# A graph layer on one core: layer norm shared out anew between ScalarE and VectorE, the edge table stored on another queue

## The diff under test

The two large stores of `comb_dram` are issued by SyncE behind the loads of x instead of by ScalarE. Of the first two slices ScalarE now writes `x - mean` to `h_sb`, tile by tile, and squares it from there, one operation for each slice; it scales nothing. VectorE normalizes all four slices, two ahead of `match(0)` and two behind it. The sum of slice 0 moves ahead of `take_rows`, the last slice's subtraction ahead of `count_below(0)`, and the splits of h go behind the first and third batches of one-hots instead of the second and fourth.

```diff
+                sp.wait_ge(comb_made, 2)
+                for rows in row_groups:
+                    sp.dma_start(comb_dram[0:E, :].rearrange("(p e) w -> p (e w)", p=ROWP)[rows, :],
+                                 comb_sb[rows, :].bitcast(i32)).then_inc(comb_out, 16)
...
-                act.wait_ge(comb_made, 2)
-                for rows in row_groups:
-                    act.dma_start(comb_dram[0:E, :].rearrange("(p e) w -> p (e w)", p=ROWP)[rows, :],
-                                  comb_sb[rows, :].bitcast(i32)).then_inc(comb_out, 16)
-                for s in range(ACT_SLICES):
-                    act.wait_ge(mean_made, s + 1)
-                    for t in range(CUTS[s], CUTS[s + 1]):
-                        last = nc.scalar.activation(sq_sb[:, t, :], x_sb[:, t, :], ACT.Square, bias=mean[:, t:t + 1])
-                    last.then_inc(squared, 1)
-                for s in range(ACT_SLICES, SLICES):
+                for s in range(SLICES):
                     at = slice(CUTS[s], CUTS[s + 1])
-                    act.wait_ge(mean_sub, s - ACT_SLICES + 1)
+                    if s < ACT_SLICES:
+                        act.wait_ge(mean_made, s + 1)
+                        for t in range(CUTS[s], CUTS[s + 1]):
+                            last = nc.scalar.activation(h_sb[:, t, :], x_sb[:, t, :], ACT.Identity, bias=mean[:, t:t + 1])
+                        last.then_inc(centered, 1)
+                        act.wait_ge(centered, s + 1)
+                    else:
+                        act.wait_ge(mean_sub, s - ACT_SLICES + 1)
                     nc.scalar.activation(sq_sb[:, at, :], h_sb[:, at, :], ACT.Square).then_inc(squared, 1)
...
-                def scale():
-                    act.wait_ge(scale_made, 1)
-                    for s in range(ACT_SLICES):
-                        for t in range(CUTS[s], CUTS[s + 1]):
-                            last = nc.scalar.activation(h_sb[:, t, :], x_sb[:, t, :], ACT.Relu,
-                                                        bias=shift[:, t:t + 1], scale=rstd[:, t:t + 1])
-                        last.then_inc(h_scaled, 1)
...
                 take_codes(0)
-                scale()
+                take_part(0)
...
                         if j == 0 and u == 2:
-                            take_part(0)
-                        if j == 0 and u == 5:
                             take_part(1)
...
                 pack_src()
+                sum_features(0)
                 take_rows()
-                for s in range(ACT_SLICES):
-                    find_mean(s).then_inc(mean_made, 1)
-                for s in range(ACT_SLICES, SLICES - 1):
+                negative_mean(0).then_inc(mean_made, 1)
+                sum_features(1)
+                negative_mean(1).then_inc(mean_made, 1)
+                for s in range(ACT_SLICES, SLICES):
                     subtract_mean(s)
+                variance(0)
                 count_below(0)
                 set_pointers(0)
-                subtract_mean(SLICES - 1)
-                for s in range(SLICES):
+                for s in range(1, SLICES):
                     variance(s)
                 count_below(1)
                 set_pointers(1)
+                reciprocal_root()
+                normalize(0, ACT_SLICES)
                 match(0)
-                normalize()
+                normalize(ACT_SLICES, SLICES)
                 dve.wait_ge(const_made, 3)
                 for j in range(DTS):
                     for b in range(batches_of(j)):
                         hots(j, b)
-                        if j == 0 and b == 1:
+                        if j == 0 and b == 0:
                             rest_of_h()
-                        if j == 0 and b == 3:
+                        if j == 0 and b == 2:
                             rest_of_rest()
```

More of the change, by code:

```diff
@@ L170, in build_gnn_layer @@
         mean = sb("mean", [P, NT])
-        shift = sb("shift", [P, NT])
         var = sb("var", [P, NT])
@@ L230, in build_gnn_layer @@
         first_made, rows_found, rows_made_idx = sem("first_made"), sem("rows_found"), sem("rows_made_idx")
[L231 to L234, removed]
+        mean_made, centered, mean_sub, squared, var_made, std_made = (
+            sem("mean_made"), sem("centered"), sem("mean_sub"), sem("squared"), sem("var_made"), sem("std_made"))
+        h_made, h_out, part_made, rest_made = sem("h_made"), sem("h_out"), sem("part_made"), sem("rest_made")
         rest_in_parts = sem("rest_in_parts")
@@ L341, in _ @@
                                      dst[E - 1:E].rearrange("(p e) -> p e", e=1)).then_inc(next_in, 16)
-                        sp.wait_ge(h_made, SLICES - ACT_SLICES)
-                        sp.wait_ge(h_scaled, ACT_SLICES)
+                        sp.wait_ge(h_made, SLICES)
                         sp.dma_start(h_dram.rearrange("(t p) f -> p t f", p=P), h_sb[:, :, :]).then_inc(h_out, 16)
@@ L374, in root @@
                                          scale=1.0 / F).then_inc(std_made, 1)
-                def scale():
-                    act.wait_ge(scale_made, 1)
-                    for s in range(ACT_SLICES):
-                        for t in range(CUTS[s], CUTS[s + 1]):
-                            last = nc.scalar.activation(h_sb[:, t, :], x_sb[:, t, :], ACT.Relu,
-                                                        bias=shift[:, t:t + 1], scale=rstd[:, t:t + 1])
-                        last.then_inc(h_scaled, 1)
                 def take_part(part):
                     if part == 0:
-                        act.wait_ge(h_made, SLICES - ACT_SLICES)
-                        act.wait_ge(h_scaled, ACT_SLICES)
+                        act.wait_ge(h_made, SLICES)
                         nc.scalar.copy(h_parts[:, :, 0, :], tops(h_sb)).then_inc(part_made, 1)
@@ L555, in add_bias @@
                     tiles = slice(2 * f, 2 * f + tiles_in(f))
+                    pool.wait_ge(centered, ACT_SLICES)
                     pool.wait_ge(mean_sub, SLICES - ACT_SLICES)
-                    pool.wait_ge(h_scaled, ACT_SLICES)
                     pool.wait_ge(w_in, 80)
@@ L596, in per_node, with sum_features @@
                     return bc(ap[:, CUTS[s]:CUTS[s + 1]].rearrange("p (t o) -> p t o", o=1), [P, count, F])
-                def find_mean(s):
+                def sum_features(s):
                     at = slice(CUTS[s], CUTS[s + 1])
@@ L601, in find_mean, with negative_mean @@
                     chain(nc.vector.tensor_reduce(mean[:, at], x_sb[:, at, :], AX.X, ALU.add))
+                def negative_mean(s):
+                    at = slice(CUTS[s], CUTS[s + 1])
                     return nc.vector.tensor_scalar(mean[:, at], mean[:, at], -1.0 / F, None, ALU.mult)
@@ L605, in subtract_mean @@
                     at = slice(CUTS[s], CUTS[s + 1])
-                    chain(find_mean(s))
+                    sum_features(s)
+                    chain(negative_mean(s))
                     nc.vector.tensor_tensor(h_sb[:, at, :], x_sb[:, at, :], per_node(mean, s),
@@ L613, in variance, with reciprocal_root, normalize @@
                     nc.vector.tensor_reduce(var[:, at], sq_sb[:, at, :], AX.X, ALU.add).then_inc(var_made, 1)
-                def normalize():
+                def reciprocal_root():
                     dve.wait_ge(std_made, 1)
                     chain(nc.vector.reciprocal(rstd[:, :], std[:, :]))
-                    by_act = slice(0, CUTS[ACT_SLICES])
-                    nc.vector.tensor_tensor(shift[:, by_act], mean[:, by_act], rstd[:, by_act], ALU.mult).then_inc(scale_made, 1)
-                    for s in range(ACT_SLICES, SLICES):
+                def normalize(first, last):
+                    for s in range(first, last):
                         part = h_sb[:, CUTS[s]:CUTS[s + 1], :]
@@ L671, in rest_of_h @@
                 def rest_of_h():
-                    dve.wait_ge(h_made, SLICES - ACT_SLICES)
-                    dve.wait_ge(h_scaled, ACT_SLICES)
+                    dve.wait_ge(h_made, SLICES)
                     nc.vector.tensor_tensor(rest_sb, h_sb[:, :, :], tops(h_sb), ALU.subtract).then_inc(rest_made, 1)
```

## The computation

```
h = maximum(layernorm(x), 0)                     # x: 6250 x 64, f32
msg = h[src] + edge_attr                         # 206250 edges, dst sorted
agg = segment_sum(msg, dst, num_segments=6250)
out = x + (relu(agg @ W1 + b1) @ W2 + b2)
```

## Where the time went without the edit

| | before |
|---|---|
| median of the runs | 523.81 us |
| profiled execution | 524.75 us, span 523.0 us |
| TensorE busy | 463.2 us (89%) |
| VectorE busy | 434.3 us (83%) |
| ScalarE busy | 385.9 us (74%) |
| GpSimd busy | 330.8 us (63%) |
| chain that ended last | TensorE 87%, VectorE 7%, issue 3%, DMA 2% |
| mean granted TensorE clock | 0.994 |

### Its profile

How to read it: one execution, slowest core, us unless ns; L and a number is a source line. 1 busy time by engine, 2 the same in 40 slices (tenths; PEclk the granted TensorE clock), 3 DMA queues, 4 the chain that set the end, 5 groups by cost and what they waited for, 6 DMA issues and landing times.

```text
span 523.0 us, 28262 instructions
## 1 busy us (share of the span) xinstructions
PE 463.2 (89%) x12541; PEld 407.2 (78%) x12541; DVE 434.3 (83%) x527; ACT 385.9 (74%) x525; POOL 330.8 (63%) x226
## 2 busy tenths in 40 slices
PE   1014889799999999999999999999999999999994
PEld 1013678688888888888888888888898888888883
DVE  4789899677988988898898889889888987969550
ACT  2679878576878787787778778878787877877720
POOL 5587986465596687668668667866966875216000
PEclk9999999899999999999999999999999999999998
DMA  9676048645554645555574565456456545544300
GB/s 204 191 211 190 13 113 219 164 129 144 163 138 133 174 132 142 157 151 143 131 187 124 150 157 152 133 137 179 131 140 164 139 137 158 141 141 112 99 3 10
DMA packets 142767, 73.70 MB, mean 141 GB/s; under 512 B 26780, under 2 KB 140686, under 8 KB 142518
## 3 DMA queue, kind: packets, MB, share of 16 engines
q1 hardware_dynamic: 139241, 65.32, 46.4%
q0 software_dynamic: 3168, 4.90, 3.8%
q10 hardware_dynamic: 234, 1.65, 0.8%
HBM read 66.98 MB, written 4.86 MB: 137 GB/s over the span
## 4 chain that ended last, share of the span: by engine, by line
PE 87%; DVE 7%; issue 3%; DMA 2%; POOL 0%; ACT 0%; SPq 0%; DVEq 0%
PE sum_ps L883 26%; PE sum_ps L905 21%; PE count_ps L870 18%; PE sum_ps L891 13%; PE sum_ps L920 3%; PE sum_ps L927 3%; DVE lo_hot L712 1%; PE sum_ps L855 1%; DMA dst_sb<-in_dst 1%; DMA g<-in_dst,row_i 1%; DVE hi_hot L712 1%; DVE counts L637 1%; DVE var L613 1%; DVE counts L674 1%; DVE h_parts L678 1%
## 5 line engine op out<-in xcount | busy, mean ns | idle before, releaser
L432 ACT CAST counts<-count_ps 128x882 bf16<-128x882 f32 (+2 forms) x369 | 327.0, 972 | 59.4 <-PE count_ps L870 58.3
L712 DVE TENSOR_TENSOR lo_hot<-lo_table,codes 128x3328 bf16<-128x3328 bf16 (+3 forms) x123 | 232.5, 1890 | 47.9 <-PE count_ps L870 45.9
L539 POOL DMA_INDIRECT ell<-comb_rows,ell_idx x50 | 135.6, 2713 | 103.3 <-DVE ell_idx L684 74.2
L883 PE MATMUL sum_ps<-counts,h_parts 128*128 128x256 bf16 (+1 forms) x1225 | 145.4, 272 | 0.1
L870 PE MATMUL count_ps<-hi_hot,lo_hot 64*128 64x49 bf16 x6256 | 115.8, 183 | 24.4 <-DVE hi_hot L712 9.0
L870 PEld LDWEIGHTS count_ps<-hi_hot,lo_hot 64*128 64x128 bf16 x6256 | 98.2, 94 | 47.7 <-issue 33.1
L883 PEld LDWEIGHTS sum_ps<-counts,h_parts 128*128 128x128 bf16 x1225 | 114.3, 98 | 18.4 <-issue 0.4
L905 PE MATMUL sum_ps<-e_hot,edges 128*64 128x24 f32 x3528 | 112.4, 217 | 0.2 <-issue 0.2
L905 PEld LDWEIGHTS sum_ps<-e_hot,edges 128*64 128x64 f32 x3528 | 107.1, 138 | 3.0 <-issue 0.3
L712 DVE TENSOR_TENSOR hi_hot<-hi_table,codes 128x1300 bf16<-128x1300 bf16 (+3 forms) x123 | 102.0, 829 | 0.0
L519 POOL DMA_INDIRECT g<-in_dst,row_i x49 | 87.1, 1778 | 21.2 <-issue 11.1
(11 more groups left out here) (110 smaller groups left out, 191.5 us busy)
## 6 DMA issues: line engine op xcount, KB each, us to landing
edges<-in_edge_attr SPq DMA_DIRECT2D x294, 192.0 KB
h_rows<-h_sb SPq DMA_DIRECT2D x1, 1568.0 KB, 10.0
x_sb<-in_x SPq DMA_DIRECT2D x4, 384.0 KB, 10.1
out<-o_sb SPq DMA_DIRECT2D x24, 64.0 KB
comb_rows<-counts ACTq DMA_DIRECT2D x1, 1443.8 KB
dst_rows<-in_dst SPq DMA_DIRECT2D x49, 18.0 KB
ell<-comb_rows,ell_idx POOLq DMA_INDIRECT x50
g<-in_dst,row_i POOLq DMA_INDIRECT x49
```

Source lines behind the costliest of these rows:

```text
L432: nc.scalar.copy(counts[j % 2][:, :, 0:2 * half].rearrange("p s (h i) -> p h s i", h=2)[:, :, :, first + a:first + b], count_ps[u % 3][:, ...
L539: nc.gpsimd.indirect_dma_start(out=ell[j % 2][0:rows, h, :, :].rearrange("p s w -> p (s w)"), out_offset=None, in_=comb_dram[:, :], in_off ...
L712: return nc.vector.tensor_tensor(out_ap.rearrange("p i (a t) -> p i a t", t=2), bc(table_ap.rearrange("p (o a t) -> p o a t", o=1, t=2), [ ...
L883: nc.tensor.matmul(sum_ps[m % 2][:, 0:cols], parts[:, s, 0:2 * F], counts[m % 2][:, s, 0:cols], start=(s == 0), stop=False, skip_group_che ...
```

## A guess before measuring

TensorE ends nearly every wait from about 57 us, its second-tile counts' start (56.10 us) being set by VectorE. Gains 1.43 + 0.5 = 1.9 us: 523.8 - 1.9 = 521.9, taken as 522.0 us; range 520.8 to 524.6 us.

## On the chip

The kernel now needs 0.93% more time.

| | before | after |
|---|---|---|
| median, runs of one job | 524.1 us (10 runs) | 528.84 us (10 runs) |
| lowest and highest | 522.51 to 526.58 | 526.37 to 537.96 |
| ratio after to before | | 1.0093, 95% interval 1.0063 to 1.0124 |
| profiled execution | 524.75 us, span 523.0 | 534.92 us, span 533.2 |
| mean granted TensorE clock, profiled | 0.994 | 0.975 |

The change made the kernel slower by 0.9%.

A forecast was written before the change was run, and what follows sets the result against it.

The forecast's parts named there:

- Scaling leaves ScalarE, so VectorE's idle 1.43 us before the split of h goes: Before VectorE's split of h: ScalarE no longer scales 24 tiles (8.06 us), so VectorE's 1.43 us wait for them goes.
- The last slice's subtraction falls into the wait for the first gather, a net head start of 0.5 us: VectorE's 2.46 us gather wait absorbs 2.2 us of fourth-slice work; normalizing adds 1.89, a dropped product saves 0.18: net 0.5.
- The sum of 1.9 us at TensorE's counts: At the second destination tile's first counts, 56.10 us before: 1.43 + 0.5 = 1.9 us gained, reaching the kernel's end.
- The store is free: Edge table store queued behind x starts about 1 us later but is needed only at 23.2 us: counted 0.
- I think that it ends at a pause of VectorE, which moves with the gain: GpSimd's gather of the third tile's slots, hanging 16.11 us before, ends at a VectorE pause, so the gain survives.
- The way to the other side, a hung gather that gives 525.4 us: Third tile's slot gather, issued 1.6 us later, hangs as long again; third match 1.6 us late; slower by over 0.2%: 0.17.

## Review

### Why the prediction was wrong

The forecast was 522.0 us and a gain; measured were 528.84 us, against 524.1 us for the kernel before in the same job. The main cause: VectorE's one-hots began while GpSimd was still issuing a gather and then ran without a pause, and GpSimd fell 10 us behind. Its late gathers came out one behind another at 60 us, in the middle of the product; beside them TensorE had holes of 1.9 us in all, and then ran at 1.2 GHz. Holding VectorE's one-hots back until GpSimd was through, 3.4 us later than in the changed kernel, brought the time to 1.0021 of the kernel before (1.0 to 1.0043). Making only the fourth step's row gathers late in the kernel before, and with them what stands behind them in GpSimd's queue, raised it to 1.0143 (1.0079 to 1.0207). In a second job the changed kernel, with a wait that held nothing, took 1.005 of the kernel before (1.0016 to 1.0084), so the size of the loss is less sure than its sign. That GpSimd's lateness makes the loss is shown by the hold and by the late rows; how a late gather reaches TensorE is read from the traces and was not tested.

- **Scaling leaves ScalarE, so VectorE's idle 1.43 us before the split of h goes: held.** The split follows the first one-hots directly.
- **The last slice's subtraction falls into the wait for the first gather, a net head start of 0.5 us: held in the number, by luck.** The first one-hots start at 30.84 instead of 31.32 us. Two terms that the sum leaves out cancel: the first slice's variance, 0.9 us, went into that wait too, and the wait ended 0.9 us later (22.16 instead of 21.23 us). Counted from its end, VectorE reached its one-hots in 8.7 instead of 10.1 us, while GpSimd, which starts from the same rows, needed 10.05 us in the kernel before until the second step's slots were issued.
- **The sum of 1.9 us at TensorE's counts: held** (54.20 instead of 56.10 us), and 1.6 us at the first high sums (55.72 instead of 57.30 us), as the last 16 of these counts waited for ScalarE's copies. All but 0.4 us of it was used up on TensorE by 60 us, where the first high sums took 4.31 instead of 3.12 us; why is open.
- **The store is free: not settled.** It was issued at 14.45 instead of 12.40 us, two microseconds later and not one. In three profiles with the new order the wait for the first rows ended at 22.2 to 22.9 us, in three with the old at 21.2 to 21.9 us; that the store did this wasn't shown. With the store put back to ScalarE the kernel took 531.67 us, and VectorE waited 4.6 us for the tail of x.
- **"I think that it ends at a pause of VectorE, which moves with the gain": the step that failed.** The rule was right; a hung gather ended each time about 1 us after VectorE's run was broken. It was applied to one gather only, the third step's slots, and VectorE's head start was booked as pure gain. In the kernel before, the second step's slots were gathered just before the first one-hots, 1.16 us at 30.12 us, with 0.04 us to spare before 31.32 us. The change let VectorE come 1.4 us sooner after the first rows than GpSimd could follow: the gather from 29.85 us hung 10.53 us, and behind it the fourth step's rows, 1.02 us at 36.94 us in the kernel before, were caught from 47.53 us on and hung 12.00 us. That VectorE's idle 1.43 us is gone did not do it: with the one-hots held back it is gone as well, and the fourth step's rows took 1.78 and 3.72 us, where they took 1.02 and 4.20 in the kernel before.
- **The way to the other side, a hung gather that gives 525.4 us: right in kind, wrong in gather and price.** It had the third match 1.6 us late; that match started at 65.37 instead of 65.24 us, with no wait before it. VectorE waited 3.66 us for the fourth step's rows instead, but TensorE did not wait for VectorE. From 60 to 64 us it stood 1.8 us in holes that no engine releases, beside GpSimd's gathers, and its second high sums started 4.3 us late (69.08 instead of 64.79 us), from a lead of 1.6 us at the first.
- **The clock was left out of the sum.** In the profiles the granted clock was 1.00 from 60 to 92 us before; after, it was 0.50 from 64 to 68 us and 0.75 from 68 to 72 us, behind a window in which TensorE was busy 2.17 of 4 us. It fell again behind windows of 2.43, 2.86 and 3.10 us, to 0.60, 0.59 and 0.50; the kernel before has one such fall, to 0.63 between 92 and 96 us. In this profiled execution TensorE's busy time carries 9.3 of the 10.2 us. Over the runs less: the median of the mean clock was 0.984 after, and 0.990 and 0.991 for the kernel before in two later jobs. Against 0.990 that is an estimated 6.4 us more at half speed (2 x 0.016 x 528 less 2 x 0.010 x 525), so at most 3.2 of the 4.7 us. And the three executions after whose clock was 0.988 to 0.991 took 526.4 to 527.4 us, still 2.3 to 3.3 us over 524.1. How much the holes cost without the clock isn't settled. Starting GpSimd's ranges late in the kernel before cost 5 us with the clock at 0.996 in the profile, so the clock is not needed for a loss. The Trainium skill, "TensorE: Matmul & The Clock Gate", section "What's actually happening", says that the throttled clock is the default and activity releases it; from 60 us on the trace agrees, with the lower clock behind the thin window and the full clock back at 1.00 from 72 to 76 us. Before that the rows show 1.00 also where TensorE was busy 0.86 of 4 us (44 to 48 us), so they do not bear it out there.

The hang can be set beside the Trainium skill, "SBUF — State Buffer", section "Who interferes with whom". It says that a VectorE operation with two SBUF inputs contends with a GpSimd instruction that reads SBUF, and that a DMA of GpSimd's which a VectorE operation seems to stall was short of port time to generate its descriptors. The trace agrees that GpSimd is kept out: 10.53 and 12.00 us for gathers that take 0.95 us alone. But the section also says that its probe did not see `tensor_tensor` stall a DMA, and it speaks of blocking for one instruction. Here all of VectorE's long operations in those stretches are `TENSOR_TENSOR`, and the gather stayed out over a run of several; the measurement decides.

### What to carry to other kernels

Before a head start of one engine is booked as gain, look which instructions of other engines it will run into: here the kernel before had its last gather issued 0.04 us before VectorE's long run began. Where VectorE goes into a long unbroken run, it can wait first for a result that GpSimd writes behind its gathers; standing 2.6 us at 32 us cost less than the late gathers at 60 us. It only brought the time back to that of the kernel before and made no gain. An increment that GpSimd's queue does by itself does not say that the gathers ahead of it are issued: VectorE went on at 31.39 us, and the gather ahead of the increment ended at 40.93 us. And a long wait of one engine need not be the cost: no wait of TensorE in the trace is for VectorE's stop of 3.7 us.

### What the runs showed of the hardware that wasn't expected

A GpSimd gather caught by VectorE's two-input operations can stay out over a whole run of them. Starting at 29.85 us it outlasted two batches of one-hots and the split of h, and ended 1.11 us after the small comparison at 39.27 us; in the second execution looked at, in which the wait added to the changed kernel held nothing, these were 30.40, 39.83 and 40.93 us. Other gathers got in earlier: the one after it, during one-hots too, took 1.82 us. What decides isn't known.

Where GpSimd, let in at last, issues gathers of about 0.95 us one behind another, TensorE's own stream has holes with no releaser. The timeline of TensorE after:

```profile
61.06 0.27 PE L866 MATMUL count_ps<-hi_hot,lo_hot 64*128 64x49 bf16 x5 [0.34 <-issue]
61.82 0.18 PE L866 MATMUL count_ps<-hi_hot,lo_hot 64*128 64x49 bf16 x1 [0.49 <-issue]
62.56 0.34 PE L901 MATMUL sum_ps<-e_hot,edges 128*64 128x24 f32 x5 [0.28 <-issue]
63.33 0.39 PE L901 MATMUL sum_ps<-e_hot,edges 128*64 128x24 f32 x3 [0.43 <-issue]
64.06 3.31 PE L901 MATMUL sum_ps<-e_hot,edges 128*64 128x24 f32 x58 [0.34 <-issue]
```

Five such holes of 0.28 to 0.49 us stand here beside the gathers of 59.84, 61.10 and 62.37 us. In the kernel before with only the rows late they come again between 63.3 and 66.2 us, beside gathers at 62.01, 63.28 and 64.54 us, five of 0.38 to 0.43 us. With GpSimd's ranges late in the kernel before there are five again, of 0.49 to 1.07 us between 57.3 and 61.5 us, beside four gathers from 55.83 to 59.69 us. In the changed kernel they are all of TensorE's idle time from 60 to 64 us, 1.8 us. No run was made to tell whether the gathers cause them.
